# The end of a four-part model on one core: head, scan, attention and experts in a new order

## The edit

The head's fc1 takes 64 rows: two blocks, one in the upper and one in the lower half of the rows, are issued behind each other. The text states are stored step by step (step, batch, chunk), so that a step reads and writes runs of 32 elements. Only four steps and eight power rounds stay in the head; the others, and the spans, are issued between the rounds of the image's scan and carry. The second states of both real parts are stacked in 128 rows by DMA (xl), so that the projection is one matmul for each text tile and not two, and only they are corrected. From the carry to the experts the rows run in four text groups, with the image rows first; the expert units use one pair of banks for each layer, and VectorE takes no part in their activations. The field's columns and the stores are permuted to match.

```diff
+TURN_AT, INPUT_AT, SCAN_AT = 8, 16, 24
+EARLY = 4
...
-        sx4 = sx.rearrange("p (g c j) -> p g c j", c=CH, j=T)
+        sxj = sx.rearrange("p (r t b j c) -> p t j r b c", r=2, t=ST, b=B, c=CH)
+        xl = ab1[:, 0:B * S]
+        xlj = xl.rearrange("p (t b j c) -> p t j b c", t=ST, b=B, c=CH)
...
+            def second_states(t):
+
+                sp.wait_ge(st_out, 4 * t + 3)
+                for r in range(2):
+                    sp.dma_start(xl[64 * r:64 * r + 64, 1024 * t:1024 * (t + 1)],
+                                 sx[64:128, 4096 * r + 1024 * t:4096 * r + 1024 * (t + 1)]).then_inc(xl_in, 16)
+
+            image_rows(0)
+            second_states(0)
+            image_rows(1)
+            for t in range(1, ST):
+                second_states(t)
...
-            for k in range(1, T + 5):
-                if k <= POWER_ROUNDS:
-                    power_round(k)
-                if k < T:
-                    step(k)
-                else:
-                    span(k - T)
-                if k == 8:
-                    image_tokens(0)
+            for i in range(1, 9):
+                power_round(i)
+                if i % 2 == 1:
+                    step(i // 2 + 1)
             image_tokens(1)
...
+            for i in range(EARLY + 1, EARLY + 4):
+                step(i)
+                power_round(i + 4)
...
 
-            for j in range(T):
-                dve.wait_ge(fx_mm, j + 1)
-                V.tensor_tensor(sx4[:, :, :, j], banks[j % 4][:, :].rearrange("p (g c) -> p g c", g=16),
-                                sx4[:, :, :, j], ALU.add).then_inc(fx_out, 1)
+            def corrected(t):
+
+                dve.wait_ge(xl_in, 32 * (t + 1))
+                for h in range(2):
+                    dve.wait_ge(fx_mm, 2 * t + h + 1)
+                    x = xlj[:, t, 2 * h:2 * h + 2]
+                    V.tensor_tensor(x, banks[h][:, :].rearrange("p (j b c) -> p j b c", j=2, c=CH), x, ALU.add).then_inc(fx_out, 1)
+
+            def attended(t):
...
+            dve.wait_ge(xl_in, 32 * ST)
+            attended(ST)
+            corrected(0)
+            normed(ST)
+            corrected(1)
+            attended(0)
+            corrected(2)
+            normed(0)
+            attended(1)
+            corrected(3)
+            normed(1)
+            for t in (2, 3):
+                attended(t)
+                normed(t)
...
-                    A(hr[2 * (u % 2) + h][:, 0:n], banks[4 * (u % 2) + h][:, 0:n], ACT.Relu, bias=c("eb1", lo=EP * h + k, n=1)
+                    A(hr[2 * (u % 2) + h][:, 0:n], banks[4 + h][:, 0:n], ACT.Relu, bias=c("eb1", lo=EP * h + k, n=1)
...
+            for ch in range(4):
+                u = EP * (ch + 1)
+                features(ch)
+                if ch == 3:
+                    for h in range(2):
+                        act.wait_ge(rh_mm, 1)
+                        A(rh[h], banks[h][:, :], ACT.Relu, bias=c("rb1")).then_inc(rh_act, 1)
+                    for h in range(2):
+                        act.wait_ge(rh_mm, 2)
+                        A(rh[2][0:32, 256 * h:256 * h + 256], banks[2 + h][0:32, 0:256], ACT.Relu, bias=c("rb1", slice(0, 32))
+                          ).then_inc(rh_act, 1)
+                relu1(u)
+                relu1(u + 1)
+                relu2(u)
+                if ch < 3:
+                    deviation(ch + 1)
+                else:
                     act.wait_ge(gate, 1)
                     A(pr, lg, ACT.Exp).then_inc(gate_act, 1)
-                if u == UA - 2:
-                    act.wait_ge(gate, 2)
-                    A(gs[:, 7], gs[:, 6], ACT.Exp).then_inc(gate_act, 1)
+                relu1(u + 2)
+                relu2(u + 1)
+                relu2(u + 2)
...
+                mm(banks[6][:, :], power(0), sxj[:, (j - 1) // 4, (j - 1) % 4], start=True, stop=True).then_inc(st_mm, 1)
...
-            for n in range(64):
-                k, q = n // 4, n % 4
-                b, xg = 4 * (k // 8) + q, k % 8
-                if n >= 4:
-                    pe.wait_ge(fc1_act, n - 3)
-                if n % 4 == 0 and n < 32:
+            for m in range(32):
+                k = m // 2
+                xg = k % 8
+                if m % 2 == 0 and k < 8:
                     pe.wait_ge(h_ready, 16 * LAYERS + 2 * xg + 2)
-                mm(banks[n % 4][:, :], c("fc1", lo=P * (b % 2), n=P), hbuf[:, b // 2, 512 * xg:512 * (xg + 1)],
-                   start=True, stop=True).then_inc(fc1_mm, 1)
-                if n >= 4 and q == 1:
+                for h in range(2):
+                    n = 2 * m + h
+                    b = 4 * (k // 8) + n % 4
+                    rows = slice(64 * h, 64 * h + 64)
+                    if n >= 4:
+                        pe.wait_ge(fc1_act, n - 3)
+                    mm(banks[n % 4][:, :], c("fc1", rows), hbuf[rows, b // 2, 512 * xg:512 * (xg + 1)],
+                       start=True, stop=True).then_inc(fc1_mm, 1)
+                if m >= 2 and m % 2 == 0:
                     head2(k - 1)
-                text_part(n)
+                if TURN_AT <= m < TURN_AT + B:
+                    turn_text(m - TURN_AT)
+                if INPUT_AT <= m < INPUT_AT + 8:
+                    text_input(m - INPUT_AT)
+                if m >= SCAN_AT:
+                    power_round(m - SCAN_AT + 1)
+                    if m % 2 == 0:
+                        step((m - SCAN_AT) // 2 + 1)
             head2(15)
+            for i in range(EARLY + 1, EARLY + 5):
+                step(i)
+                power_round(i + 4)
...
             for i in range(6):
                 d = 2 ** i
+                step(EARLY + 6 + i)
...
             for i in range(5):
+                span(i)
...
-            for j in range(T):
-                if j >= 4:
-                    pe.wait_ge(fx_out, j - 3)
-                mm(banks[j % 4][:, :], pm[:, j, :], carry, start=True, stop=True).then_inc(fx_mm, 1)
-            pe.wait_ge(fx_out, T)
-
-            for i in range(TILES):
-
-                if i < TT:
-                    t0 = P * (i % ST)
-                    parts = [(slice(0, P), [sx[:, S * (B * ri + i // ST) + t0:S * (B * ri + i // ST) + t0 + P] for ri in range(2)])]
-                else:
-                    parts = [(slice(64 * b2, 64 * b2 + 64), [si[:, B * ri + 2 * (i - TT) + b2, :] for ri in range(2)])
-                             for b2 in range(2)]
-                for rows, x in parts:
-                    for ri in range(2):
-                        ins = mm(banks[i // 8][rows, 64 * (i % 8):64 * (i % 8 + 1)], x[ri], c("cmat", lo=64 * ri, n=64),
-                                 start=(ri == 0), stop=(ri == 1))
-                if i % 8 == 7 or i == TILES - 1:
-                    ins.then_inc(ao_mm, 1)
-
-            for ch, (at, n) in enumerate(CHUNKS):
-                if ch in (0, 2):
-                    pe.wait_ge(ln_dve, 6 if ch == 0 else 8)
-                if ch >= 3:
-                    pe.wait_ge(tp2_out, ch - 2)
+
+            def carried(t):
+
+                for h in range(2):
+                    if t:
+                        pe.wait_ge(fx_out, 2 * t - 1 + h)
+                    for j in range(2):
+                        for r in range(2):
+                            ins = mm(banks[h][64 * r:64 * r + 64, 256 * j:256 * (j + 1)], pm[:, 4 * t + 2 * h + j, 64:128],
+                                     carry[:, 8 * r:8 * r + 8, :], start=True, stop=True)
+                    ins.then_inc(fx_mm, 1)
+
+            def attend(t):
+
+                pe.wait_ge(fx_out, 2 * t + 2)
+                if t:
+                    pe.wait_ge(ln_dve, 2 * t + 5)
+                for b in range(B):
+                    ins = mm(banks[2][:, 64 * b:64 * (b + 1)], xl[:, 1024 * t + P * b:1024 * t + P * (b + 1)], c("cstk"),
+                             start=True, stop=True)
+                ins.then_inc(ao_mm, 1)
+
+            def turn(ch):
+
+                n = CHUNKS[ch][1]
+                pe.wait_ge(ln_dve, 2 * ch + 8 if ch < 4 else 6)
+                if ch < 4:
+                    pe.wait_ge(tp2_out, ch + 1)
                 for k in range(n // P):
-                    t = 8 * ch + 2 * k
-                    ins = tr(banks[5 + ch % 3][:, P * k:P * (k + 1)], un[:, t:t + 2, :].rearrange("p t d -> p (t d)"), c("ident"))
+                    x = un_t[:, 8 * ch + 2 * k:8 * ch + 2 * k + 2, :] if ch < 4 else un_i[:, 2 * k:2 * k + 2, :]
+                    ins = tr(banks[3][:, P * k:P * (k + 1)], x.rearrange("p t d -> p (t d)"), c("ident"))
                 ins.then_inc(tp2_mm, 1)
+
+            def first(u):
+                ch, k = MOE_UNITS[u]
+                at, n = CHUNKS[ch]
+                if k == 0:
+                    pe.wait_ge(tp2_out, u // EP + 1)
+                if u:
+                    pe.wait_ge(e1_act, 2 * u)
+                for h in range(2):
+                    rows = slice(64 * h, 64 * h + 64)
```

(186 more changed lines are left out.)

132 lines of the change are left out of this document (40 added, 92 removed).

## What the kernel has to compute

```python
h = image_layers(x)                         # 4 spectral layers, (8, 64, 64, 64) channels last
h = gelu(h @ fc1_w + fc1_b)                 # 64 -> 128, per pixel
img = (h @ fc2_w + fc2_b)                   # (8, 64, 64): 64 tokens of 64
txt = text_field(x_txt, positions)          # (8, 512, 64)
h = concat([img, txt], axis=1)              # image tokens come first
u = layernorm(h)
Bu = u @ B                                  # complex: two real parts
# linear recurrence over the 576 tokens, a 2x2 matrix for each of 64 channels
s1, s2 = scan(M, dt * Bu)                   # only the second state is used
h = h + real(s2 @ C.T) + D * u
u = layernorm(h)
gates = softmax(top2(softmax(relu(u @ rw1 + b) @ rw2 + b)))     # 2 of 6 experts
e = relu(relu(u @ ew1 + b) @ ew2 + b) @ ew3 + b                 # all 6 experts
out = h + sum(gates * e)
```

## Baseline

| stretch (us from start) | what runs | length | PE busy | DVE busy | ACT busy | PE clock |
|---|---|---|---|---|---|---|
| 934 to 965 | head, first part | 31.0 | 27.6 | 18.1 | 29.6 | 0.84 |
| 965 to 1071 | head, with text and scan | 106.0 | 102.7 | 45.5 | 37.0 | 1.00 |
| 1071 to 1105 | image tokens, image scan, carry | 34.0 | 19.0 | 15.5 | 1.8 | 0.58 to 0.95 |
| 1105 to 1124.3 | correction of the text states | 19.3 | 17.0 | 15.5 | 0 | 0.84 |
| 1124.3 to 1165.4 | projection, normalisation, transposes | 41.1 | 33.4 | 17.9 | 2.9 | 0.51 to 0.65 |
| 1165.4 to 1214.7 | router, expert units, gates | 49.3 | | | | |
| 1214.7 to 1272.2 | outputs and stores | 57.5 | | | | |

### One profiled run, no edit

How to read it: one execution, slowest core, us unless ns; L and a number is a source line. 1 busy time by engine, 2 the same in 40 slices (tenths; PEclk the granted TensorE clock), 3 DMA queues, 4 the chain that set the end, 5 groups by cost and what they waited for, 6 DMA issues and landing times.

```text
span 1272.2 us, 27308 instructions
## 1 busy us (share of the span) xinstructions
PE 1082.5 (85%) x10542; PEld 659.1 (52%) x10542; DVE 766.6 (60%) x1162; ACT 665.2 (52%) x883; POOL 173.5 (14%) x164
## 2 busy tenths in 40 slices
PE   7999979888688978589989597988869996897896
PEld 3455668544458734349744266764423322375275
DVE  2001758658667847686858675775873542453567
ACT  2222256677865677774667775566787213001610
POOL 1000012212102211201212201221232000000022
PEclk9777888899799889698989888789979998765998
DMA  2000746740146860045851035561000000000001
GB/s 73 20 16 1 221 151 238 184 158 1 43 115 238 230 196 1 11 126 183 267 157 78 1 95 176 206 172 40 1 34 1 0 3 2 1 1 1 1 13 26
DMA packets 45097, 110.57 MB, mean 87 GB/s; under 512 B 9929, under 2 KB 9929, under 8 KB 44809
## 3 DMA queue, kind: packets, MB, share of 16 engines
q1 hardware_dynamic: 35296, 90.74, 22.1%
q10 hardware_dynamic: 9216, 16.78, 5.6%
q0 software_dynamic: 448, 1.19, 0.3%
HBM read 73.83 MB, written 1.18 MB: 59 GB/s over the span
## 4 chain that ended last, share of the span: by engine, by line
PE 54%; issue 21%; DVE 11%; ACT 5%; POOL 4%; DMA 4%; DVEq 1%; POOLq 0%; SPq 0%; ACTq 0%
PE bank L1161 8%; PE bank L1146 6%; PE bank L1113 4%; PE bank L1321 3%; PE bank L1049 3%; PE bank L1188 3%; PE bank L1123 3%; PE bank L1038 2%; PE bank L1445 2%; PE bank L1365 2%; DVE eb L536 2%; PE bank L1296 2%; PE bank L1067 2%; DMA abuf<-stage 2%; POOL eb L386 2%
## 5 line engine op out<-in xcount | busy, mean ns | idle before, releaser
L1230 PE MATMUL bank<-cst,abuf 128*128 128x256 f32 x512 | 133.0, 403 | 20.4 <-ACT hbuf L923 10.6
L1161 PEld LDWEIGHTS bank<-big 128*64 128x64 f32 x4096 | 134.2, 145 | 18.1 <-issue 18.1
L1161 PE MATMUL bank<-big 128*64 128x16 f32 x4096 | 137.6, 214 | 7.0 <-issue 6.8
L583 DVE BATCH_NORM_STATS2 stats<-hbuf 128x6 f32<-128x512 f32 x128 | 85.1, 688 | 89.5 <-ACT hbuf L923 86.4
L1230 PEld LDWEIGHTS bank<-cst,abuf 128*128 128x128 f32 x512 | 93.8, 195 | 85.4 <-issue 46.5
L524 DVE TENSOR_SCALAR rb<-xd,tv 128x512 f32<-128x512 f32 x128 | 107.7, 882 | 17.1 <-DVE xd L518 12.8
L851 ACT ACTIVATE eb<-xd,tv 128x512 f32<-128x512 f32 x128 | 85.3, 714 | 48.9 <-POOL basis L388 40.1
L382 POOL TENSOR_TENSOR basis<-eb 128x512 f32<-128x512 f32 x32 | 41.4, 1293 | 493.0 <-DVE eb L536 439.8
L1146 PE MATMUL bank<-cst,abuf 128*64 128x64 f32 x2048 | 83.2, 253 | 17.0 <-DMA abuf<-stage 15.1
L1146 PEld LDWEIGHTS bank<-cst,abuf 128*64 128x64 f32 x2048 | 79.7, 167 | 21.9 <-DMA abuf<-stage 18.8
L862 ACT ACTIVATE rb<-rb 128x1024 f32<-128x1024 f32 x64 | 67.6, 1057 | 42.4 <-DVE rb L529 31.3
(11 more groups left out here) (270 smaller groups left out, 1671.1 us busy)
## 6 DMA issues: line engine op xcount, KB each, us to landing
big<-wspec SPq DMA_DIRECT2D x128, 512.0 KB, 5.6
abuf<-stage SPq DMA_DIRECT2D x64, 256.0 KB, 3.4
abuf<-big ACTq DMA_DIRECT2D x64, 256.0 KB, 4.2
abuf<-toks SPq DMA_DIRECT2D x8, 256.0 KB, 3.6
abuf<-ctail SPq DMA_DIRECT2D x1, 1036.5 KB, 4.8
posb<-pos SPq DMA_DIRECT2D x4, 256.0 KB, 3.2
posb<-pos POOLq DMA_DIRECT2D x4, 256.0 KB, 7.6
out<-tok SPq DMA_DIRECT2D x8, 128.0 KB, 2.0
```

The costliest lines, as they stand in the source:

```text
L583: V.bn_stats(stats[:, q, :], hbuf[:, q % BP, 512 * (q // BP):512 * (q // BP + 1)]).then_inc(o_stats, 1)
L1161: ins = mm(banks[p % 2][64 * i:64 * i + 64, :].rearrange("p (b k r) -> p k b r", b=B, r=2)[:, kx], wring[:, n % NW, 512 * i + C * k:512 * ...
L1230: ins = mm(banks[OB[(2 * pair + hh) % NO]][:, 256 * h:256 * (h + 1)], abuf[:, 2 * xg + h, P * (2 * jj + hh):P * (2 * jj + hh + 1)], c("idf ...
```

## On the chip

Change in run time: -4.5%.

The changed kernel takes 1218.07 us, the median of four runs (1209.59 to 1224.72), against 1275.32 us before, run beside it: a ratio of 0.9547, 95% interval 0.9483 to 0.961, so 57 us less. Run once more with the experiments it took 1211.67 us (1204.47 to 1217.87) against 1270.68: 0.9515, 0.9478 to 0.9551.

A forecast was written before the change was run, and what follows sets the result against it. The prediction took one chain changing hands between TensorE and VectorE as the bound, with TensorE's work pacing the head. Terms -48 + 17 + 8 - 18 = -41 gave 1234 us, put at 1236 for clock, range 1217 to 1256.

The forecast's parts named there:

- the TensorE work that left the head: Head: half-height pairs save about 20 us, scan steps about 22, spans and last power rounds 6; 48 us less in sum.
- What came back: Behind the head, between the image's rounds: eleven steps at about 1.1 us and five spans at about 1, 17 us more.
- The pairs: Head fc1: two half-height matmuls share the array in about 1.06 us, like one full-height; some 24 pairs save about 20 us.
- The stride: Head scan steps: runs of 32 replace a stride of 16, 1053 to 627 ns a record; with eleven steps leaving, about 22 us.
- The step on the expert groups: Carry to router: four of five expert groups move in, about 10 us each, projection loses half its text matmuls; 8 us more.
- the hiding: Router to outputs: only three of fifteen expert units stay, hidden behind the gates' chain of about 31 us; 18 us less.
- a lower clock in a stage of short waits: Whole kernel: a stage full of short waits may get a lower clock, so 1236 us in place of 1234.
- The outputs and stores: Last stretch: the outputs stay as they were, no change in time.
- The way in which the kernel could have ended slower: Head pairs don't overlap (20 us lost), expert groups run one behind the other at low clock (45 lost): about 1300 us; chance 0.04.

## Looking back

### Why the prediction was right

**The sign and the size were right; that the time fell inside the range is in part chance.** 1236 us were forecast, 1217 to 1256; the kernel took 1218.07 us, 1 us above the lower edge, and 1211.67 us when run once more, 5 below it. Of the 57 us, 53 to 55 lie behind the layers (333.3 us before, 279.9 and 278.5 in two executions); the rest is the layers, whose code is the same and whose end moves from one execution to the next. The forecast had 39 us behind the layers, so it was 14 to 16 us too cautious, spread over several terms; the largest, 5 to 6 us, is the work that came back in the next stretch.

**The main cause is the TensorE work that left the head.** The head ran at TensorE's pace (124.8 us busy of 129.4) and fell to 81.3 and 80.3 us, with TensorE busy 74.0; 48 us were forecast, 48 and 49 came. With fc1 put back to full height the head took 96.8 us, so the half-height pairs are 15.5 us of it; added to a kernel that had the runs but all its steps in the head, they gave 11.2. The scan steps in runs of 32, alone in the old kernel, gave 12.8. The rest, some 20 to 24 us, is the steps, power rounds and spans that moved out; that part is known by difference only, no run moved them alone. So the 48 came out with its terms shifted: of the forecast 20 us by pairs and 28 by steps and spans, the pairs brought less and the others more.

**What came back was sized too high.** The forecast let the eleven steps and five spans cost 17 us in the next stretch, scan and carry; it grew by 11 and 12.5 (36.8 to 48.1 and 49.3). TensorE's work there grew by 17.8 us in the first of these (20.7 to 38.5), so the work came, but a part of it fell into time in which TensorE had been idle: 16.1 us before, 9.6 after. The forecast gave the time in which the two engines wait for each other no worth.

**The pairs were sized a little high in time.** The forecast was that 24 pairs, two half-height matmuls that share the array, save 20 us. Two matmuls of the head take 1.06 us as a pair and mostly 1.72 at full height; the forecast had read 1.06 us for one at full height from one of the longer rows, most take 0.86. The 20 us held for TensorE's work (94.1 us in the head at full height, 74.0 in pairs). In time it gave 11 to 15.5: TensorE then waits 7 to 8 us before fc2 for a GELU of ScalarE, where it waited 2.7 with fc1 at full height. The Trainium skill, page "TensorEngine Tiling (Array Packing)", section "Theoretical Speedup", gives up to 2x for half the rows; the trace has 1.72 to 1.06, 1.6x.

**The stride was real, and its removal was followed by more than forecast.** A step's record took 1053 ns with a stride of 16 elements and 606 in runs; VectorE's addition 1054 and 691. The Trainium skill, page "Advanced Engine Details and Errata", section "SBUF Cachelines", says that accesses which meet a new line of 16 bytes each time pay a penalty; the stride here is 64 bytes, and these numbers agree. The forecast took the gain in the head only, as 22 us for the steps; by its own rows, 28.9 us less four steps of two records at 627 ns, it is 24. That one line alone, in the old kernel (with the text in another order, and the same work), made it 34 us faster (1238.22 against 1272.45), 29 of them behind the layers: 12.8 in the head and 18 between the carry and the outputs. Of these 18, 2.3 are the correction and 13.5 the projection, whose unchanged matmuls ran at full clock in 16.1 us and not at 0.51 in 29.6. The forecast had taken the 29.1 us of the projection as matmuls; about half was the clock. Ahead of it TensorE had waited for the strided corrections in the old kernel (busy 2.07 of 4.30 us), and hardly with runs (16.9 of 16.9). The traces of two kernels with runs show the full clock there and the one of the old kernel half of it, which fits. Nor is it one odd execution: the old kernel took at least 1264.86 us in all 18 executions, and with the line at most 1241.83 in four, 23 us apart, more than the head and the correction gained. But no run took the clock apart from the runs, so that the wait set the clock is not shown.

**The step on the expert groups came out in its terms, but the hiding is not what pays.** The forecast was 8 us lost from carry to router, where four groups of experts move in, and 18 won from router to outputs, where they no longer stand. Measured were 6 and 5 lost, 20 and 19 won, 14 to 15 in all. But with all units put back behind the router, on two pairs of banks and with VectorE's share, those two stretches took 83.9 us in place of 95.5 and 94.6, and the kernel 1205.95 us: the new arrangement of the experts costs 11 us. It is the units that cost: behind the router but with one pair of banks and ScalarE alone they take 96.1 us. A unit then needs 3.3 us against 2.07; how much of that is the banks and how much VectorE's missing share, no run separated. The old kernel with runs alone, in the old order, already stood at 91.6 us, better than the changed kernel; what pays from carry to outputs is thus the work on correction and projection and the clock that came with it, in shares that the runs do not separate. The 2 us that the forecast added for a lower clock in a stage of short waits did not come either: carry to router was granted 0.87 and 0.89, where it had been 0.55 to 0.84.

**The outputs and stores**, forecast to stay, became 3 us shorter (57.7 to 55.0 and 54.3). No run took that apart.

The way in which the kernel could have ended slower, pairs that don't overlap and groups of 25 us each, did not come: pairs overlap, and a group takes 13 us.

### What to carry to other kernels

Where one engine is busy for all of a stretch, its work is the time: make its operands contiguous first, because a stride can be paid by every engine that touches the tile (here TensorE and VectorE; one line gave 34 us), then pack and move. Before work is moved into the shadow of another stage, compare what a unit costs in its new place: a unit of 2.07 us on two pairs of banks and two engines became 3.3 us on one pair and one engine, and the shadow was worth less than that. And a sum that comes out right does not show its terms; taking one part out does.

### What the hardware showed that was not expected

The layers are the same in all seven kernels, and yet their end lies between 931.9 and 943.1 us in eight executions; so a change of a few microseconds behind them is read from the stage and not from the total. The stretch of scan and carry, the same code in five executions, took 43.0 us at a granted clock of 1.00, 44.8 at 0.96, 48.0 and 48.1 at 0.89 and 49.3 at 0.86, so part of what moved behind the head is paid at a clock that differs from one execution to the next. And one short wait may have cost more than its length: after 4.3 us in which TensorE was busy only 2.07, the old projection was granted half the clock, 1.2 in place of 2.4 GHz, for 29.6 us, although TensorE was then busy without a break.
